# GNN, attention and expert block on one core: one 128-node span per edge group, added with row masks, and loads and scatters placed anew

## The edit

- Bounds: a group whose nodes span less than 128 rows becomes one pair, whose one-hots count from the group's first tile with the keys taken modulo 128. Its sum is added to each tile that it reaches (one or two), and a column of 0 or 1 for each row selects the rows of the tile. A wider group keeps one pair for each tile. The bounds are kept in two sets (pairs and adds; first tile and first row), prepared in `index` and in a new function `keyed`.
- The add is a loop over the tiles of the pair, with one multiply-and-add each; the loads of the bounds stand behind a group instead of ahead of it.
- The edge groups of the keys stage start two key tiles later (`KEYS_AHEAD`), and the last of them follows the keys.
- The constants are loaded behind the first two gathered groups. The first two sets of expert weights are issued ahead of the last round's work on ScalarE. The scatters of the windows stand behind later groups.
- The wait for the mixed rows moves from `mix_out` into the next group.

```diff
@@ -71,7 +73,9 @@
 
 def sent_group(d):
     r = DISPATCH[d][1]
-    return EARLY + BLK * 5 + 1 + LEAD if r is None else KG + RB * (r + 3) + 1 + 4
+    if r is None:
+        return EARLY + BLK * 6 + SL - 1
+    return KG + RB * (r + 3) + (5 if d == LAST_D - 1 else SL + 1)
 
 
 TOTAL = 2 * LG * X
...
@@ -377,6 +388,8 @@
                 sp.wait_ge(y0_kept, t + 1)
                 sp.wait_ge(y1_kept, t + 1)
                 sp.dma_start(y_v[t * P:t * P + rows_kept], ys[0:rows_kept, j, :, :]).then_inc(y_stored[j], 16)
+            for s in range(CONSTS_BEHIND):
+                sp.wait_ge(gathered[s], 16 * GT)
             sp.dma_start(vecs[:, :, :], a["vecs"][:, 0:4, :]).then_inc(const_loaded, 16)
             for dst, name in ((ones, "ones"), (blockmask, "blockmask"), (wqT, "wqT"), (b1T, "b1T"), (w1T, "w1T"), (w2T, "w2T"),
                               (wg, "wg"), (bg, "bg"), (eb1T, "eb1T"), (capcol, "capcol"),
@@ -475,10 +488,12 @@
                     scaled(t + SCALES_AHEAD)
 
             pool.wait_ge(ranges_ready, 1)
-            pool.dma_start(range_dram.rearrange("(p k) m -> p k m", k=RK), rng3[0:NG // RK, :, :])\
-                .then_inc(ranges_stored, 16)
-            pool.wait_ge(ranges_stored, 16)
-            pool.dma_start(ranges[:, :], range_dram.rearrange("(o g) k -> o (g k)", o=1).to_broadcast([P, NG * 2]))\
+            for b in range(2):
+                pool.dma_start(range_dram[b].rearrange("(p k) m -> p k m", k=RK), rng3[0:NG // RK, b, :, :])\
+                    .then_inc(ranges_stored, 16)
+            pool.wait_ge(ranges_stored, 32)
+            pool.dma_start(ranges[:, :, :, :].rearrange("p b g m -> p (b g m)"),
+                           range_dram.rearrange("(o b) g m -> o (b g m)", o=1).to_broadcast([P, 2 * NG * 2]))\
                 .then_inc(ranges_loaded, 16)
 
             for j in range(LG):
@@ -686,8 +701,17 @@
             query(0)
             act.wait_ge(bias_ready, 1)
             act.wait_ge(const_loaded, 16 * CONSTS)
+            e_reg = act.alloc_register("act_expert")
+
+            def early_weights(v):
+                act.load(e_reg, visite[0:1, v:v + 1])
+                load_weights(act.snap(e_reg, min_val=0, max_val=X - 1), v % 2)
             for i in range(ROUNDS + 2):
                 stage = [i - r if r is not None else None for _, r in DISPATCH]
+                if i == ROUNDS + 1:
+                    act.wait_ge(plan_ready, 1)
+                    early_weights(0)
+                    early_weights(1)
                 for d in range(LAST_D):
                     if stage[d] == 1:
                         scale_rows(d)
@@ -713,14 +737,6 @@
                     if stage[d] == 1:
                         turned(d, 1)
                         turned(d, 2)
-            e_reg = act.alloc_register("act_expert")
-
-            def early_weights(v):
-                act.load(e_reg, visite[0:1, v:v + 1])
-                load_weights(act.snap(e_reg, min_val=0, max_val=X - 1), v % 2)
-            act.wait_ge(plan_ready, 1)
-            early_weights(0)
-            early_weights(1)
             act.activation(table_use[:, :], eps[:, :], ACT.Gelu)
 
 
@@ -826,24 +842,28 @@
 
             for used in onehot_used[1:]:
                 pe.sem_inc(used, 1)
-            pe.matmul(banks[:, 0, 0:C], zeros[:, 0:P], zeros[:, :], start=True, stop=True).then_inc(onehot_used[0], 1)
-            pe.matmul(banks[:, 1, 0:C], zeros[:, 0:P], zeros[:, :], start=True, stop=True).then_inc(pair_done, 1)
+            for c in range(CC):
+                cleared = pe.matmul(banks[:, 1, c * P:(c + 1) * P], zeros[:, :], zeros[:, :], start=True, stop=True)
+            cleared.then_inc(pair_done, 1)
+            pe.matmul(banks[:, 0, 0:P], zeros[:, :], zeros[:, :], start=True, stop=True).then_inc(onehot_used[0], 1)
             pair = pe.alloc_register("pe_pair")
             pe.reg_mov(pair, 0)
+            need, last_adds = pe.alloc_register("pe_need"), pe.alloc_register("pe_last_adds")
+            pe.reg_mov(need, 0)
+            pe.reg_mov(last_adds, 1)
             bounds = [pe.alloc_register(f"pe_bound{k}") for k in range(2 * BLK)]
 
             def load_bounds(first):
 
-                pe.load(bounds, ranges[0:1, bass.ds(first, 2 * BLK)])
+                pe.load(bounds, ranges[0:1, 0, first:first + BLK, :].rearrange("p g m -> p (g m)"))
 
             def edges(k, slot):
 
                 b = 2 * (BLK - 1 - k)
-                with pe.Fori(pe.snap(bounds[b], min_val=0, max_val=NT - 1),
-                             pe.snap(bounds[b + 1], min_val=1, max_val=NT)):
+                with pe.Fori(0, pe.snap(bounds[b], min_val=1, max_val=NT)):
                     p = pe.snap(pair, min_val=0, max_val=NG * NT)
 
-                    pe.wait_ge(pair_added, p + ONE)
+                    pe.wait_ge(pair_added, pe.snap(need, min_val=0, max_val=NG * NT) + ONE)
                     for j in range(GT):
                         pe.wait_ge(onehot_ready, p * GT + (j + 1))
                         mm = pe.matmul(banks[:, bass.ds(p % 2, 1), 0:C], oh[:, k % 2, j, :],
@@ -852,11 +872,13 @@
                                        start=(j == 0), stop=(j == GT - 1))
                         mm.then_inc(pair_done if j == GT - 1 else onehot_used[j], 1)
                     pe.reg_add(pair, pair, 1)
+                    pe.reg_add(need, need, last_adds)
+                    pe.reg_alu(last_adds, bounds[b + 1], 0, ALU.max)
 
             def group(q):
-                if q % BLK == 0:
-                    load_bounds(2 * (NG - BLK - q))
                 edges(q % BLK, q % SL)
+                if q % BLK == BLK - 1 and q < NG - 1:
+                    load_bounds(NG - BLK - q - 1)
 
             def keys(t):
                 if t >= 2:
@@ -953,12 +975,13 @@
 
 
             pe.wait_ge(ranges_loaded, 16)
+            load_bounds(NG - BLK)
             keys(0)
             for t in range(NT):
                 if t + 1 < NT:
                     keys(t + 1)
-                if t % 2 == 0:
-                    group(t // 2)
+                if t >= KEYS_AHEAD and t % 2 == 0:
+                    group((t - KEYS_AHEAD) // 2)
                 if t == 0:
                     pe.wait_ge(mask_kept, 1)
                 summed(t)
@@ -973,6 +996,7 @@
                     last = pe.transpose(turn_bank[:, (k * CC + c) * P:(k * CC + c + 1) * P],
                                         gs[:, k, c * P:(c + 1) * P], ident[:, :])
             last.then_inc(g_turned, 1)
+            group(KG - 1)
             pe.wait_ge(b2c_ready, 1)
             for m in range(CC):
                 for c in range(CC):
@@ -1153,12 +1177,28 @@
                 dve.scalar_tensor_tensor(idx[:, :], src3[:, 0, :], float(R), src3[:, 1, :], ALU.mult, ALU.add)\
                    .then_inc(idx_ready, 1)
                 dve.tensor_copy(dstf[:, :], src3[:, 2, :]).then_inc(dstf_ready, 1)
+
+
+
                 ch = Chain(dve, dve_r)
-                r2, r3 = rng2[0:NG // RK], rng3[0:NG // RK]
+                r2, r3, s2 = rng2[0:NG // RK], rng3[0:NG // RK], span2[0:NG // RK]
+                windows, adds, lo, row = r3[:, 0, :, 0], r3[:, 0, :, 1], r3[:, 1, :, 0], r3[:, 1, :, 1]
                 ch.step(dve.tensor_reduce(r2[:, :, 0], dstrow, AX_X, ALU.min))
                 ch.link(dve.tensor_reduce(r2[:, :, 1], dstrow, AX_X, ALU.max))
-                ch.link(dve.tensor_scalar(r3, r2, P.bit_length() - 1, None, ALU.arith_shift_right))
-                dve.tensor_scalar(r3[:, :, 1], r3[:, :, 1], 1.0, None, ALU.add).then_inc(ranges_ready, 1)
+                ch.step(dve.tensor_scalar(lo, r2[:, :, 0], P.bit_length() - 1, None, ALU.arith_shift_right))
+                ch.step(dve.tensor_scalar(windows, r2[:, :, 1], P.bit_length() - 1, None, ALU.arith_shift_right))
+                ch.link(dve.tensor_tensor(s2[:, 0, :], r2[:, :, 1], r2[:, :, 0], ALU.subtract))
+                ch.step(dve.scalar_tensor_tensor(row, lo, float(-P), r2[:, :, 0], ALU.mult, ALU.add))
+                ch.step(dve.tensor_tensor(windows, windows, lo, ALU.subtract))
+                ch.link(dve.tensor_scalar(s2[:, 0, :], s2[:, 0, :], float(P), None, ALU.is_lt))
+                ch.link(dve.tensor_tensor(s2[:, 1, :], s2[:, 0, :], windows, ALU.mult))
+                ch.step(dve.tensor_scalar(adds, s2[:, 1, :], 1.0, None, ALU.add))
+                ch.step(dve.tensor_tensor(row, row, s2[:, 1, :], ALU.mult))
+                ch.step(dve.scalar_tensor_tensor(windows, windows, 1.0, s2[:, 1, :], ALU.add, ALU.subtract))
+                ch.wait()
+                alone(dve)
+                dve.engine_nop().then_inc(ranges_ready, 1)
+                return ch.n
 
             def early(k):
                 for f, back in ((seen, 0), (spread, 1), (normed, 2)):
@@ -1183,31 +1223,63 @@
             started = dve.alloc_register("dve_started")
             dve.reg_mov(started, 0)
             used = dve.alloc_register("dve_used")
+            dve.reg_mov(used, 0)
```

(110 more changed lines are left out.)

## The program it belongs to

```python
xn = layernorm(x)                                  # x: 3125 nodes x 256
# graph part: 50000 edges, sorted by dst, dst = int(3125 * u**2) with u uniform in 0..1
msg = xn[src] * edge_weight[:, None]
agg = segment_sum(msg, edge_type * N + dst)        # 8 relations
gnn = einsum('nrbi,rbio->nbo', agg, W_rel)         # block-diagonal, 8 blocks of 32
# attention part: linear attention with elu + 1 over all nodes, then an MLP, with two layernorms
x = x + gnn + mix(xn)
# expert part: top 2 of 8 experts for each node, 256 -> 1024 -> gelu -> 256
x = x + experts(layernorm(x))
```

## Where the time went without the edit

| | |
|---|---|
| time, median of 3 | 1067.99 us (1067.18 to 1071.24) |
| profiled execution, time / span | 1067.29 us / 1065.5 us |
| PE busy | 880.8 us (83%) |
| GpSimd (POOL) busy | 557.4 us (52%) |
| VectorE (DVE) busy | 523.9 us (49%) |
| ScalarE (ACT) busy | 322.4 us (30%) |
| mean granted TensorE clock | 0.941 |

### One profiled run, no edit

One profiled execution on the slowest core, in us unless ns is written; L12 is line 12 of the kernel. 1 busy time (PEld: TensorE's weight loads), 2 busy tenths in 40 slices (PEclk: granted clock), 3 DMA queues, 4 the chain that ended last, 5 costly groups with the idle time before them and its releaser, 6 DMA issues.

```text
span 1065.5 us, 19234 instructions
## 1 busy us (share of the span) xinstructions
PE 880.8 (83%) x5024; PEld 754.5 (71%) x5025; DVE 523.9 (49%) x1878; ACT 322.4 (30%) x744; POOL 557.4 (52%) x585
## 2 busy tenths in 40 slices
PE   4885799897788676864999999999619999999995
PEld 2443677676667565753888888888519989899994
DVE  4663344587778786874545444344312222222221
ACT  2443122143335233330222222222204333333432
POOL 4453777577555177577777777776141121212211
PEclk9999899999899898887899999999759999999998
DMA  8889433233322133237466666675331452524221
GB/s 293 348 336 324 139 106 106 82 105 104 104 70 75 41 110 119 68 106 264 138 190 184 199 188 207 220 218 180 114 107 31 114 168 60 165 62 114 35 40 21
DMA packets 57435, 150.58 MB, mean 141 GB/s; under 512 B 11463, under 2 KB 34519, under 8 KB 49368
## 3 DMA queue, kind: packets, MB, share of 16 engines
q0 software_dynamic: 29072, 65.35, 23.4%
q1 hardware_dynamic: 22336, 44.64, 11.7%
q10 hardware_dynamic: 5960, 39.80, 10.0%
HBM read 105.60 MB, written 44.15 MB: 141 GB/s over the span
## 4 chain that ended last, share of the span: by engine, by line
PE 61%; DVE 18%; issue 7%; DMA 5%; DVEq 3%; POOL 2%; ACTq 2%; ACT 2%; SPq 1%; POOLq 0%
PE banks L1052 17%; PE banks L1044 16%; PE banks L849 14%; PE banks L811 4%; DVE oh L1217 3%; PE banks L872 2%; DVE scratch L1303 2%; DVE scratch L1277 2%; PE banks L801 1%; DMA ln2b<-in_vecs 1%; PE banks L1031 1%; DVE acc L1199 1%; DMA ys<-expert_rows 1%; PE banks L865 1%; DVE scratch L1312 1%
## 5 line engine op out<-in xcount | busy, mean ns | idle before, releaser
L517 POOL DMA_INDIRECT ys<-rel_messages,idx x392 | 378.0, 964 | 154.1 <-issue 125.7
L849 PE MATMUL banks<-ys,oh 128*128 128x256 f32 x976 | 248.3, 404 | 61.4 <-DVE oh L1217 60.3
L734 ACT ACTIVATE ys<-banks,eb1T 128x128 f32<-128x128 f32 x432 | 155.2, 367 | 360.4 <-PE banks L1044 335.6
L849 PEld LDWEIGHTS banks<-ys,oh 128*128 128x128 f32 x976 | 188.2, 201 | 104.5 <-issue 80.2
L1217 DVE TENSOR_SCALAR oh<-iota,dstf,ew 128x128 f32 x488 | 143.5, 361 | 88.7 <-issue 36.8
L565 POOL DMA_INDIRECT out<-scratch,toki x34 | 52.6, 1548 | 210.0 <-DVEq L1666 195.6
L1044 PE MATMUL banks<-ys,xnT 128*128 128x128 f32 x896 | 111.0, 283 | 7.7 <-ACT ys L734 6.3
L1044 PEld LDWEIGHTS banks<-ys,xnT 128*128 128x128 f32 x896 | 108.1, 198 | 10.8 <-ACT ys L734 7.7
L1044 PE MATMUL banks<-ys,xn 128*128 128x128 f32 x832 | 100.0, 277 | 6.3 <-ACT ys L734 6.3
L1044 PEld LDWEIGHTS banks<-ys,xn 128*128 128x128 f32 x832 | 96.9, 192 | 8.7 <-ACT ys L734 7.8
L1052 PE MATMUL banks<-xnT,ys 128*128 128x256 f32 x448 | 101.3, 379 | 0.0
(11 more groups left out here) (202 smaller groups left out, 920.9 us busy)
## 6 DMA issues: line engine op xcount, KB each, us to landing
rel_messages<-ys SPq DMA_DIRECT2D x24, 1024.0 KB, 4.5
xnT<-in_ew ACTq DMA_DIRECT2D x18, 1024.0 KB, 6.6
xn<-in_ew ACTq DMA_DIRECT2D x18, 1024.0 KB, 7.0
ys<-expert_rows SPq DMA_DIRECT2D x56, 132.0 KB, 3.0
ys<-rel_messages,idx POOLq DMA_INDIRECT x392
out<-acc SPq DMA_DIRECT2D x5, 640.0 KB, 3.8
acc<-in_x SPq DMA_DIRECT2D x1, 1280.0 KB, 15.3
expert_rows<-padrows SPq DMA_DIRECT2D x9, 132.0 KB, 1.7
```

The source lines that it names most:

```text
L517: pool.indirect_dma_start(out=ring[:, q % SL, j, :], out_offset=None, in_=y_dram[:, :], in_offset=bass.IndirectOffsetOnAxis(ap=idx[:, c:c ...
L734: act.activation(h[:, m, :], up_banks[m % UB][:, m // UB * P:m // UB * P + P], ACT.Gelu, bias=eb1T[:, bass.ds(e, 1), m:m + 1].rearrange("p ...
L849: mm = pe.matmul(banks[:, bass.ds(p % 2, 1), 0:C], oh[:, k % 2, j, :], ring[:, slot, j, :] if isinstance(slot, int) else ring[:, bass.ds(s ...
```

## Timing with the edit

New time over old: 0.9555, so faster.

| | before | after |
|---|---|---|
| time, median | 1069.51 us (1067.18 to 1071.24, 4 runs) | 1022.12 us (1020.84 to 1022.16, 4 runs) |
| ratio | | 0.9555, 95% interval 0.9531 to 0.9579 |
| span of the profiled execution | 1065.5 us | 1020.4 us |
| PE busy | 880.8 us | 836.7 us |
| POOL busy | 557.4 us | 556.8 us |

The kernel is 4.45% faster, 47 us. The first fence holds the page's costliest groups of the kernel after that answer to the earlier trace rows (line, engine, operation, count, then busy us, mean ns of one, idle us before and its releaser); the last line is the new add.

The account below looks back on a forecast made before the run. VectorE and TensorE were taken to pace the keys stage and attention rounds, GpSimd's gathers the expert steps. Gains of 12 + 28 + 5 + 6 less costs of 4 and 16 gave 31 us, so 1037 us, range 1016 to 1059.

Parts of the forecast that it names:

- Pairs by stage: Of 24 removed pairs of group and tile, about 6 fall in the keys stage, 14 in the rounds, 4 in the steps.
- Keys stage, 12 us expected from the pairs: In the keys stage, paced by VectorE and TensorE, removed pairs at about 2.0 us each gain 12 us.
- Rounds, 28 us expected at 2.0 us a pair: In the attention rounds, paced by VectorE and TensorE, 14 removed pairs at about 2.0 us each gain 28 us.
- Expert steps, nothing expected: In the expert steps, the 8 us of removed pairs bring nothing, since GpSimd's gathers pace them.
- Key preparation, -4 us expected: Preparing the keys is added work that costs 4 us.
- Loop, register work and second load of bounds, -16 us expected: In the rounds, inner loop, register work and second bounds load expose 0.35 us a group, 45 times: 16 us lost.
- The strongest way to a slower kernel: Unhidden nested loop and register loads cost VectorE 1.3 us or more a group, 59 us, giving 1076 us; chance slower 0.07.
- Placements, 5 + 6 = 11 us expected: Moved keys and constants fill some of the first wait, 5 us; later scatters let GpSimd gather on, 6 us.
- The 5 us for keys and constants: Keys ahead of the first group and constants behind the first gathers fill some of the first wait: 5 us gained.
- The 6 us for the later scatters: GpSimd gathers on where it waited, so the last early scatter starts once its slots are there: 6 us gained.

## Review

### Why the prediction was right, and where its sum was too small

The forecast was 1037 us, by a sum of 31 us, with a range of 1016 to 1059; 1022.12 us was measured, 47 us faster. Direction, cause and range held. The sum was a third too small, most of all by the term for the removed passes in the attention rounds. By stage it held 13 us for the keys stage (12 + 5 - 4) and 18 us for the rounds (28 + 6 - 16); the two profiles show 20.7 and 25.5 us.

The main cause: 24 passes over a group and a tile (pairs) are gone, 122 to 98. With the new machinery and the placements kept but no group in one span, the kernel took 1078.35 us, so the removed pairs are worth 56.2 us.

- Pairs by stage. The prediction counted 6 in the keys stage, 14 in the rounds, 4 in the expert steps. The one-hots show the same numbers: 464 of 488 are left with one span in the keys stage alone (6 pairs), and 408 with one span except in the steps, against 392 (4 pairs). Right.
- Keys stage, 12 us expected from the pairs. One span there alone took the time from 1078.35 to 1064.08, 14.3 us, of which 10.9 us are there when the stage ends. Right in size.
- Rounds, 28 us expected at 2.0 us a pair. Measured 41.4 us for 14 pairs, 3.0 each. This is the term that was mis-sized most. The 2.0 us came from one group in which TensorE was ready for the second pair at once, and they held four one-hots and an add. The add stays (123 adds before and after). On average, though, VectorE also waits: before it can write a group's second set of one-hots into the same buffers, TensorE has to have read the first. Two kernels that differ in the rounds' pairs alone show it over 12 rounds: 13 pairs fewer are 35.2 us, 2.7 a pair, of which 1.3 are one-hots, 0.9 that wait (12.1 us, then none), and the rest other idle time. In the kernel before that wait was 14.3 us over the rounds. That a second set of buffers would give the 0.9 us back is not shown; no run has one.
- Expert steps, nothing expected, as GpSimd's gathers pace them. With four pairs more in the steps the kernel took 1022.68 us against 1022.12. Right. From the first DMA of the last scatter in the rounds to that of the scatter behind the last edge group it took 297.1 us before and 296.3 after.
- Key preparation, -4 us expected. It takes VectorE 3.1 us, but ahead of the first gather's landing, for which VectorE waits another 3.7 us. With it the keys stage ended at 197.1 us, and without it, at the same pairs and placements, at 198.3: it cost nothing that shows.
- Loop, register work and second load of bounds, -16 us expected (0.35 us a group in the rounds). With the same pairs and placements the kernel with them, the key preparation and the moved wait took 1078.35 us and that without all of them 1062.86: 15.5 us. Right in size. The strongest way to a slower kernel, 59 us of it, did not come; its 1076 us left out the prediction's own 4 us of key preparation.
- Placements, 5 + 6 = 11 us expected. Taken out of the changed kernel they cost 17.2 us (1039.34 against 1022.12), and alone on the kernel before they gave 8.0. The 5 us for keys and constants were too small: the keys stage ends 7.4 us earlier by them on the kernel before, 8.1 on the changed one. The 6 us for the later scatters were right for the changed kernel: with the scatters alone put back it took 1028.61 us, 6.5 more. On the kernel before the same scatters gave next to nothing, 1.2 us from the end of the keys stage to the last scatter in the rounds. There the rounds were slow enough for GpSimd to wait anyhow, and a scatter moved later mostly turned a wait for slots into one for a free ring slot (64.6 us of waits, 56.0 with the placements alone). After, GpSimd has 15.5 us of waits left, and a scatter that blocks the gathers shows in the time. So the scatters' gain hangs on the shorter rounds, which the prediction did not say. From the last scatter in the rounds to the one behind the last group, the kernel with the old placements takes 4.1 us more (300.4 us against 296.3); no run shows why.

From 1070.8 us before, the measured steps are: placements 8.0 faster, the machinery 15.5 slower, pairs in the keys stage 14.3 faster, in the rounds 41.4, in the steps 0.6, which is 1022.1. They are the steps from one kernel to the next, so they add up whatever their cause, and each holds for its place in the order only. The 9.2 us by which the placements are worth more at the end than at the start (17.2 and 8.0) lie in the 56.2 us of the pairs here; taken in the other order they would count for the placements.

The share of the three other placements (constants, key lead, expert weights) was not measured one by one.

### What to carry to other kernels

Cost a removed pass by what really goes with it, and by the wait in it, not by the neatest case in the timeline: here the add stayed, and the wait to write the same buffer again was 12.1 us over 13 passes. Price it in each stage by what paces that stage; here the same pass was worth 2.4 us, 3.0 us and nothing. Two changes that relieve two engines working in step don't add up: relieving the slower one first makes the other's waits count, so placements that gave 8.0 us alone were worth 17.2 us afterwards, and are to be tried again after each large change.

### What the runs showed of the hardware that was not expected

Register work and hardware loops on VectorE show as idle time of the engine: an inner loop, several register operations and one more load of bounds, with the wait for the mixed rows moved, cost 0.33 us a pair in the rounds (16.2 us over 49 pairs), of which 0.06 us are the multiply-and-add itself (479 ns against 415 ns for the plain add of the same 128 x 256 from the banks). The first instruction behind a group, where registers are set and bounds loaded, starts after 0.7 us of idle time (19.3 us in 28 cases), which was not there with the plain bounds and adds. An operation over 128 x 392 values with both operands in on-chip memory took VectorE only 0.56 us, so preparing the keys of all 50000 edges once, in 3.1 us, is 0.03 us for each of the 98 groups, where one masked add takes 0.48 us.
